# Experts started on 16 early slots inside the attention block

### Which function is being tuned?

```python
h = tok(x, gamma, beta, W, b)                       # 128 x 169 x 128
h = h + attn(layernorm(h), Wq, Wv, Wk)              # sigmoid q, k, v; masked softmax per image
t = layernorm(h)
probs = softmax(t @ Ws + bs)                        # 8 experts
route, share = argmax(probs), max(probs)
h = h + share * (gelu(t @ W1[route] + b1[route]) @ W2[route] + b2[route])
```

### What does the change do?

The batches of attention become 11, the last of three steps. After the batch that ends at step 25 the plan counts the rows placed so far and builds a table of 16 slots that are full by then; the final count leaves these out and makes a second table of the other 76 slots. The experts' code moves into attention's block: its step 0 stands behind attention's step 43, and its buffers lie in columns of `hnT` (the normalised tokens) that attention has passed. The 16 slots are loaded once their rows are scattered. The final count, the second table and the packed words stand in VectorE's expert steps 6 to 10, and the padding is stored after the 16 loads, all from SyncE's queue. Slots in flight go from 8 to 16, the loop body from 8 to 16 steps, the straight steps ahead of it from 8 to 28, and the ring of output rows from 4 to 8.

```diff
-BATCH_SIZES = [2, 3, 5, 5, 5, 5, 5, 4, 3, 3, 2, 1]
+BATCH_SIZES = [2, 3, 5, 5, 5, 5, 5, 4, 3, 3, 3]
 BATCHES = [(sum(BATCH_SIZES[:i]), n) for i, n in enumerate(BATCH_SIZES)]
 RING = 15
+EARLY_BATCH = 5
+EARLY_SLOTS = 16
...
-SLOT_UNROLL = 8
-RUN = SLOT_UNROLL + 2
-WORDS = SLOTS - RUN + 1
-OUT_RING = 4
+SLOT_UNROLL = 16
+LATER = SLOTS - EARLY_SLOTS
+RUN = 10
+WORDS = LATER - RUN + 1
+OUT_RING = 8
+HALVES = 4
...
-        STEPS = TRIPLES + 5
+        STEPS = TRIPLES + 4
+        COUNT_AT = sum(BATCH_SIZES[:EARLY_BATCH + 1]) + 4
+        COLUMNS_AT, ROW_AT, TABLE_AT, SHARES_AT = COUNT_AT + 1, COUNT_AT + 2, COUNT_AT + 3, COUNT_AT + 6
+        EXPERTS_AT = TRIPLES
+        LAST_RUN = kept.run[len(BATCHES) % 2][0:SLOTS, :]
...
-                plan.sync(sp)
+                load_rows = experts.loader(sp)
+                sp.wait_ge(plan.s_early, 1)
+                sp.wait_ge(s_xhi, experts.over)
+                sp.wait_ge(s_xlo, experts.over)
+                for b in range(EARLY_BATCH - 3, EARLY_BATCH + 1):
+                    sp.wait_ge(s_sc[b % 4], scattered(b))
+                for j in range(EARLY_SLOTS):
+                    load_rows(0, j)
+                plan.fill(sp)
+                for b in range(len(BATCHES) - 4, len(BATCHES)):
+                    sp.wait_ge(s_sc[b % 4], scattered(b))
+                experts.load_later(sp, load_rows)
...
+                experts.gpsimd(pool)
...
@@ ScalarE, at the end of attention's steps @@
+                    if n >= EXPERTS_AT:
+                        experts.peeled(experts_step, n - EXPERTS_AT)
+                experts.rest(act, experts_step, STEPS - EXPERTS_AT)
...
@@ VectorE, in attention's steps @@
+                    if n == TABLE_AT:
+                        plan.early_table(dve)
...
+                    if n == COUNT_AT:
+                        plan.early_count(dve, kept.run[(EARLY_BATCH + 1) % 2][0:SLOTS, :])
+                    if n == COLUMNS_AT:
+                        plan.early_columns(dve)
+                    if n == SHARES_AT:
+                        plan.early_shares(dve)
+                    if n >= EXPERTS_AT:
+                        experts.peeled(experts_step, n - EXPERTS_AT)
+                experts.rest(dve, experts_step, STEPS - EXPERTS_AT)
...
@@ TensorE, in attention's steps @@
+                    if n == ROW_AT:
+                        plan.early_row_of_columns(pe)
+                    if n >= EXPERTS_AT:
+                        experts.peeled(experts_step, n - EXPERTS_AT)
+                experts.rest(pe, experts_step, STEPS - EXPERTS_AT, load_words)
...
@@ class Plan @@
+        def slots_of(dve, run, more):
+
+            link(dve, nc.vector.tensor_tensor(f[:, 0, :], run, c[:, C_RUN0:C_RUN0 + EXPERTS], ALU.subtract))
+            link(dve, nc.vector.tensor_scalar(f[:, 1, :], f[:, 0, :], float(more), None, ALU.add))
+            link(dve, nc.vector.tensor_copy(n_i[:, 0, :], f[:, 1, :]))
+            link(dve, nc.vector.tensor_scalar(n_i[:, 1, :], n_i[:, 0, :], int(np.log2(SLOT)), None, ALU.arith_shift_right))
+            link(dve, nc.vector.tensor_copy(f[:, 2, :], n_i[:, 1, :]))
+
+        def columns(dve):
+
+            link(dve, nc.vector.tensor_tensor(nle[:, :, :], le[:, :, :], f[:, 2, :].unsqueeze(1).broadcast_to(sq), ALU.mult))
+            link(dve, nc.vector.tensor_reduce(f[:, 3, :], nle[:, :, :], AX.X, ALU.add))
+            link(dve, nc.vector.tensor_tensor(ge[:, :], f[:, 3, :], s.broadcast_to([SLOTS, EXPERTS]), ALU.is_le))
+            nc.vector.tensor_reduce(sl[:, 0:1], ge[:, :], AX.X, ALU.add)
+            link(dve, nc.vector.tensor_tensor(gd[:, :], ge[:, :], f[:, 4, :], ALU.mult))
+            nc.vector.tensor_scalar(sl[:, 1:2], sl[:, 0:1], float(EXPERTS - 1), None, ALU.min)
+            link(dve, nc.vector.tensor_reduce(sl[:, 2:3], gd[:, :], AX.X, ALU.add))
+            link(dve, nc.vector.scalar_tensor_tensor(out=sl[:, 3:4], in0=s, scalar=float(SLOT), in1=sl[:, 2:3],
+                                                     op0=ALU.mult, op1=ALU.add))
...
+            slots_of(dve, run, 0)
...
+        def early_table(dve):
+            dve.wait_ge(s_early_row, 1)
+            nc.vector.tensor_copy(table[:, 0:2, 0:EARLY_SLOTS], early_ps.rearrange("p (n s) -> p n s", n=2)).then_inc(s_early, 1)
+
+        def count(dve, run):
+
+            nc.vector.tensor_copy(run_i[:, :], run[0:1, :]).then_inc(s_counted, 1)
+            slots_of(dve, run, SLOT - 1)
...
+        def later_table(dve):
             dve.wait_ge(s_row, 1)
-            link(nc.vector.tensor_copy(xs[:, 0, :], row_ps[0:1, 0:SLOTS]))
-            nc.vector.tensor_copy(table[:, 0:2, :].rearrange("p n s -> p (n s)"), row_ps[0:1, 0:2 * SLOTS])
+            link(dve, nc.vector.tensor_copy(xs[:, 0, :], later_ps[:, 0:LATER]))
+            nc.vector.tensor_copy(table[:, 0:2, EARLY_SLOTS:], later_ps.rearrange("p (n s) -> p n s", n=2)).then_inc(s_later, 1)
...
+        def fill(sp):
+
+            rows = kept.by_expert
+            sp.wait_ge(s_pad, 2)
+            sp.dma_start(rows[DUMMY:DUMMY + SLOT, :].rearrange("(p k) c -> p k c", k=2), pad[:, :, :]).then_inc(s_fill, 16)
+            sp.wait_ge(s_counted, 1)
+            for x in range(EXPERTS):
+                at = sp.value_load(run_i[0:1, x:x + 1], min_val=0, max_val=DUMMY - SLOT)
+                sp.dma_start(rows[bass.ds(at, SLOT), :].rearrange("(p k) c -> p k c", k=2), pad[:, :, :]).then_inc(s_fill, 16)
+            sp.wait_ge(s_fill, 16 * (EXPERTS + 1))
...
@@ class Experts @@
+    PEEL = 28
+    COUNT, JUMPS, COLUMNS, ROW, WORDS_AT = 6, 7, 8, 9, 10
...
+        self.pay = cut(SLOT_UNROLL * 2 * PAY).rearrange("p (j k c) -> p j k c", k=2, c=PAY)
+        self.xn = cut(2 * 2 * D).rearrange("p (j k c) -> p j k c", k=2, c=D)
+        self.g = cut(2 * FC * SLOT).rearrange("p (j c x) -> p j c x", c=FC, x=SLOT)
+        self.o = cut(OUT_RING * 2 * D).rearrange("p (j k c) -> p j k c", k=2, c=D)
+        self.xh, self.xl = (cut(2 * SLOT, F16).rearrange("p (j x) -> p j x", x=SLOT) for _ in range(2))
+        self.gh, self.gl = (cut(HALVES * FC * SLOT, F16).rearrange("p (j c x) -> p j c x", c=FC, x=SLOT) for _ in range(2))
+
+        self.over = -(-used // TRIPLE)
+
+        b = kept.banks
+        self.t_ps, self.up_ps, self.down_ps = b[0:2], [(b[2], b[3]), (b[4], b[6])], (b[5], b[7])
...
+    def rest(self, eng, step, first, round_begins=lambda i: None):
+
+        for n in range(first, self.PEEL):
+            self.peeled(step, n)
+        loops = (SLOTS - self.PEEL) // SLOT_UNROLL
+        with eng.Fori(0, loops) as i:
+            round_begins(i)
+            for j in range(self.PEEL, self.PEEL + SLOT_UNROLL):
+                step(i, j, lambda lag: True)
+        for n in range(self.PEEL + SLOT_UNROLL * loops, SLOTS + self.LAST):
+            step(loops, n - SLOT_UNROLL * loops, lambda lag, n=n: n - lag < SLOTS)
...
+    def load_later(self, sp, load):
+        sp.wait_ge(self.plan.s_later, 1)
+        with sp.Fori(0, SLOTS // SLOT_UNROLL - 1) as i:
+            for j in range(SLOT_UNROLL, 2 * SLOT_UNROLL):
+                load(i, j)
+        for j in range(SLOT_UNROLL, SLOT_UNROLL + SLOTS % SLOT_UNROLL):
+            load(SLOTS // SLOT_UNROLL - 1, j)
...
+        def step(i, j, live):
+            peeled = isinstance(i, int) and i == 0
+            if live(0):
+                normalise(i, j)
+            if live(1):
+                low(i, j - 1)
+            if peeled and j == self.COUNT:
+                plan.count(dve, last_run)
+            if peeled and j == self.JUMPS:
+                plan.jumps(dve)
+            if peeled and j == self.COLUMNS:
+                plan.later_columns(dve)
+            if live(3):
+                gelu_low(i, j - 3)
+            if peeled and j == self.ROW:
+                plan.later_table(dve)
+            if live(4):
+                finish(i, j - 4)
+            if peeled and j == self.WORDS_AT:
+                plan.words(dve)
...
+        def load_words(i):
+
+            if words[0] is None:
+                pe.wait_ge(plan.s_words, 1)
+            for half in range(2):
+                at = self.PEEL - self.LAST + 8 * half - EARLY_SLOTS
+                words[half] = pe.value_load(table[0:1, 2, bass.ds(SLOT_UNROLL * i + at, 1)], min_val=0,
+                                            max_val=EXPERTS ** RUN - 1)
+
+        def expert_of(i, j):
+            if isinstance(i, int):
+                return self.expert(pe, SLOT_UNROLL * i + j)
+            half, k = divmod(j - self.PEEL + self.LAST, 8)
+            if half == 2 or half == 1 and k < 2:
+                half, k = half - 1, k + 8
+            return (words[half] >> 3 * k) & (EXPERTS - 1)
...
+        def step(i, j, live):
+            peeled = isinstance(i, int) and i == 0
+            if live(1):
+                if peeled and j == self.ROW + 1:
+                    pe.wait_ge(plan.s_later, 1)
+                transposes(i, j - 1)
+            if live(2):
+                up(i, j - 2, expert_of(i, j - 2))
```

(164 more changed lines are left out.)

373 lines of the change are left out of this document (148 added, 225 removed).

### Where does the old version spend its time?

One profiled execution on the slowest core, in us unless ns is written; L12 is line 12 of the kernel. 1 busy time (PEld: TensorE's weight loads), 2 busy tenths in 40 slices (PEclk: granted clock), 3 DMA queues, 4 the chain that ended last, 5 costly groups with the idle time before them and its releaser, 6 DMA issues. The chain is left out here.

```text
span 889.9 us, 26612 instructions
## 1 busy us (share of the span) xinstructions
PE 788.2 (89%) x7918; PEld 720.6 (81%) x7931; DVE 679.3 (76%) x2565; ACT 628.5 (71%) x1382; POOL 552.5 (62%) x660
## 2 busy tenths in 40 slices
PE   3789999998699999999999996089999999999993
PEld 2779999997488888888889885069999999999973
DVE  5889999999578576675666678268888888888872
ACT  1868999998655556665655552068888888998882
POOL 3749999998103517447455676526666666666654
PEclk9899999999699999999999998589999999999997
DMA  8979889892214223333322221222333323233320
GB/s 349 415 294 347 301 323 326 284 333 110 92 39 139 64 66 110 103 92 89 89 79 69 80 84 47 96 68 82 86 84 87 85 75 87 81 89 86 88 64 4
DMA packets 71642, 121.98 MB, mean 137 GB/s; under 512 B 11890, under 2 KB 59467, under 8 KB 68744
## 3 DMA queue, kind: packets, MB, share of 16 engines
q1 hardware_dynamic: 58568, 97.55, 33.1%
q0 software_dynamic: 12416, 22.87, 7.9%
q10 hardware_dynamic: 576, 0.54, 0.2%
HBM read 85.86 MB, written 36.12 MB: 137 GB/s over the span
## 5 line engine op out<-in xcount | busy, mean ns | idle before, releaser
L913 POOL DMA_INDIRECT rows_by_expert<-attn_payload,attn_row_index x171 | 170.4, 997 | 174.9 <-DVE attn_row_index L1188 125.5
L1551 POOL DMA_INDIRECT out<-ffn_out_rows,ffn_rows x184 | 193.8, 1053 | 115.3 <-DVE ffn_x_n L1612 79.5
L1580 ACT ACTIVATE ffn_gelu<-bank,b_sb 128x256 f32<-128x256 f32 x368 | 144.0, 482 | 2.6 <-PE bank L1681 2.6
L688 PE MATMUL bank<-tok_scaled_weights,tok_x_row 128*128 128x128 f32 x1192 | 140.7, 275 | 0.8 <-ACT tok_scaled_weights L358 0.3
L688 PEld LDWEIGHTS bank<-tok_scaled_weights,tok_x_row 128*128 128x128 f32 x1192 | 138.7, 192 | 2.1 <-DVE tok_scaled_weights L602 1.1
L1697 PE MATMUL bank<-w_hi,ffn_gelu_hi 128*128 x736 | 131.0, 219 | 0.0
L1699 PE MATMUL bank<-w_hi,ffn_gelu_lo 128*128 x736 | 130.2, 219 | 0.0
L1629 DVE TENSOR_TENSOR ffn_gelu_lo<-ffn_gelu,ffn_gelu_hi 128x1024 f16<-128x1024 f32 x92 | 112.8, 1226 | 22.8 <-ACT ffn_gelu_hi L1591 20.7
L1698 PE MATMUL bank<-w_lo,ffn_gelu_hi 128*128 x736 | 130.1, 219 | 0.1
L446 POOL TENSOR_SCALAR tok_scaled_weights<-tok_w,tok_gamma 128x128 f32<-128x128 f32 x169 | 115.0, 693 | 13.4 <-PE bank L673 9.5
L358 ACT ACTIVATE tok_scaled_weights<-tok_w,tok_gamma 128x128 f32<-128x128 f32 x358 | 113.7, 397 | 2.9 <-PE bank L688 2.8
(11 more groups left out here) (214 smaller groups left out, 2028.0 us busy)
## 6 DMA issues: line engine op xcount, KB each, us to landing
tok_x_row<-x_tiles SPq DMA_DIRECT2D x11, 3328.0 KB, 12.3
ffn_rows<-rows_by_expert SPq DMA_DIRECT2D x92, 132.0 KB, 2.2
h_rows<-tok_h_row SPq DMA_DIRECT2D x13, 832.0 KB, 12.5
hnT<-x_img SPq DMA_DIRECT2D x7, 1352.0 KB, 17.1
attn_h_in<-h_rows SPq DMA_DIRECT2D x42, 192.0 KB
attn_w_ffn_f<-w SPq DMA_DIRECT2D x8, 512.0 KB, 3.8
tok_x_row<-x_tiles SPq DMA_DIRECT2D x2, 1536.0 KB, 31.3
out<-ffn_out_rows,ffn_rows POOLq DMA_INDIRECT x184
```

The lines of the kernel that those rows point to most:

```text
L688: last = nc.tensor.matmul(o, tile(t, k), wg[:, t % 4, k, :], start=False, stop=k == TILES_IN - 1 and i == n - 1)
L913: nc.gpsimd.indirect_dma_start(out=kept.by_expert[:, :], out_offset=bass.IndirectOffsetOnAxis(ap=idx[0:rows, b % 4, TILES * j + k:TILES * ...
L1551: nc.gpsimd.indirect_dma_start(out=out[:, :], out_offset=bass.IndirectOffsetOnAxis(ap=pay[:, j % SLOT_UNROLL, k, D + 3:D + 4].bitcast(I32) ...
L1580: last = nc.scalar.activation(g[:, j % 2, c, :], up_ps[j % 2][c // 2][:, c % 2 * SLOT:(c % 2 + 1) * SLOT], ACT.Gelu, bias=kept.b1[:, bass. ...
```

### What were the times without the change?

| | |
|---|---|
| time, median of 3 (lowest to highest) | 891.39 us (891.37 to 891.57) |
| time of the profiled execution | 891.76 us |
| its span in the profile | 889.9 us |
| TensorE busy, matmuls | 788.2 us (89%) |
| VectorE busy | 679.3 us (76%) |
| ScalarE busy | 628.5 us (71%) |
| GpSimd busy | 552.5 us (62%) |
| mean granted TensorE clock | 0.953 |

### What happened to the run time?

Faster: a run takes 1.3% less time than it did.

| | before | after |
|---|---|---|
| time, median (lowest to highest) | 891.38 us (889.85 to 891.57) | 879.10 us (877.75 to 880.12) |
| ratio of the times, 95% interval | | 0.9865 (0.9845 to 0.9886) |
| time of the profiled execution, its span | 891.76, 889.9 us | 878.11, 876.0 us |
| TensorE busy, matmuls | 788.2 us (89%) | 795.2 us (91%) |

What follows compares the result with a forecast made beforehand. The prediction took the gap from attention to experts to be bound by a serial chain, not work: 891.4 - 26.6 (earlier start) + 3.5 (plan) + 2 (interleaving, table switch, early table) = 870.3 us; predicted 870.5, range 865 to 877.

Steps and rivals of the forecast that it cites:

- The gap between attention and experts is a chain: Between last logits and first up product: serial chain, up product from 582.6 to 556, 26.6 us gained, almost one for one.
- Scatters, padding and final table fit beside 16 slots: At the experts' start: 16 slots are about 52 us of work, the scatters beside them need about 25 us more.
- The plan's chain costs 3.5 us: Expert steps 6 to 10: some 7 us of VectorE operations, 0.4 us spare a step, about 3.5 us reach TensorE.
- Interleaving, table switch and early table cost 2 us: Mixing expert and attention operations, ScalarE's table switch and the early table inside attention cost about 2 us.
- Twenty more straight steps with register loads and six fewer loop turns cancel: Experts: 28 straight steps for 8, with TensorE register loads, and 4 loop turns for 10 about cancel.
- The predicted rival: Experts: straight steps and 16-step body issue 0.3 us slower in each of 92 steps, 27 us, about 898; slower 0.04.

### Why was the prediction right in its first step and too high in its gain?

**The gap between attention and experts is a chain, and time taken out of it shortens the span: right.** The first normalise was put near 549 us and came at 548.45, the first up product near 556 and came at 555.26, against 579.70 and 582.56 before. At the first down product the kernel was 26.8 us ahead, and 26.6 had been put in the sum. Counted from the end of attention's last logits to the first down product it was 27.0 us (39.65 before, 12.65 after), and five variants of the kernel after took 12.6 to 12.8 us there too. That TensorE is fully busy before 545 us was not in the rows cited for it, which begin there; from 530 to 545 it is busy 14.31 of 15 us.

**Scatters, padding and final table fit beside 16 slots: right.** The last scatter starts at 572.9 us, the second table is written at 582.94, the last padding is issued at 578.2, and the first of the later slots is loaded from 584.4, while its down product begins only at 624.0. In none of the waits listed from 560 to 640 us is TensorE kept from work by the table.

**The plan's chain costs 3.5 us, since VectorE has only 0.4 us to spare in a step: off by its size.** The working did not give 3.5 either: 7 us of operations less 0.4 in each of five steps are 5. The six steps from slot 1 to slot 6 took together 0.8 us more than six of 3.8. It was cheap only because TensorE's steps were slow there. In the run whose straight steps take 2.99 us, two of them took 3.9 and 4.55, 2.5 us in all, a microsecond under the estimate.

**Interleaving, table switch and early table cost 2 us: about 0.5 us of that is seen**, the difference between 27.3 us at the first up product and 26.8 at the first down product. No run took the three apart.

**Twenty more straight steps with register loads and six fewer loop turns cancel: wrong, and this is the step that failed.** TensorE loads a slot's expert from the table in SBUF into a register twice in a straight step, and such a step takes 3.81 us where a loop step, which gets its expert by shifting a packed word, takes 2.99. Slots 0 to 24 therefore took 93.3 us instead of 76.9, 16.4 more; fewer turns and fewer straight steps at the end gave back 4.2. That is 12.2 us net where nothing was put in the sum, and 26.8 - 12.2 = 14.6 us is what was left at slot 88. The kernel before with 28 straight steps instead of 8, and nothing else changed, shows 14.5 of these 16.4 us and gives back 4.1; the plan beside the slots is in the rest. The predicted rival, that straight code and the longer body are issued more slowly in all 92 steps, was not it either: in the loop a step stayed at 2.99 us.

So the kernel gained 12.3 us because its experts start some 27 us earlier, and it gained no more because its straight steps lost 12 of them. The main cause of that loss is the loads of the experts into registers, as four runs show. With one load for all straight steps (their slots computed with the first one's expert) and 78 wait instructions ahead, which move the loop's code to a place where it is not fetched again at each turn, the kernel took 863.03 us, 16.1 less than the change, and its straight steps 2.99 us. (Without the 78 the straight steps took 2.99 us too, but the turns of the loop some 11 us instead of 4.6, and the kernel 883.65.) With one load a slot instead of two the straight steps took 3.13 us, though the kernel took 881.92, as its turns were dear in the same way. With the loads put into the loop as well, its steps took 3.90 us and the kernel 942.97. The kernel before with 28 straight steps instead of 8, and nothing else changed, took 901.48 us against 892.08 beside it.

The two loads are alike in themselves. In the trace of the kernel after the load instruction takes 0.30 us, the register instruction behind it 0.15, and from the start of the load to the instruction behind the two in TensorE's sequencer (the part that runs its register and wait instructions) it is 0.67 us ahead of the up product and 0.65 ahead of the down product (means of 16 steps). Taking one of them out shortened the step by as much, 0.68 us. With the other out as well the step fell by only 0.14 more, to 2.99 us, at which TensorE has no idle time left (in the loop it is busy 40.00 of 40 us). The numbers fit a step that is as long as the longer of the two, the sequencer's work or the matmuls. That account is not tested: no run took out the load ahead of the up product alone.

The number was in the trace of the kernel before. Its four straight steps at the end take 3.7 to 3.9 us at a granted clock of 1.00, beside 2.99 in the loop. The prediction named the extra steps and the loads but priced neither: it took an average of 3.3 us a step, in which both kinds, the turns and the fill are mixed.

The Trainium skill (page "Runtime: NRT & Kernel Launch", section "Instruction fetch mechanics") puts a load of a register at about 200 ns. By its figure two loads would cost an estimated 0.4 us a step, half of the 0.82 that these traces show; the trace decides, with 0.30 us for the load instruction alone. The same section calls runtime control flow expensive and says that kernels prefer full unrolling where possible for that reason among others. The branch was cheap here: a turn cost 1.7 us for 16 steps (4.60 + 3.08 against twice 2.99), while the 16 straight steps that could replace it would cost 16 x 0.82 = 13 us with their loads.

### What carries over to other kernels?

When a change moves work from a loop to straight code, or back, time one step of each kind in the trace first: kernels that peel a few steps already hold both. Count the register loads in a step, as each held TensorE's sequencer for some 0.66 us here: load a value that decides an address once and keep it in its register (worth 0.68 us a step), and where several are needed, load one packed word and shift it, as the loop does in 2.99 us a step. And when code grows or shrinks, look at the instruction queue and at the steps over the loop's branch before judging an experiment: here the place of the loop's code was worth more than the thing under test.

### What was not expected of the hardware?

The same loop, 16 steps long on TensorE, is kept between turns in one place and fetched again at each turn in another. With 552 fewer instructions ahead of it, each of its turns took some 11 us instead of 4.6, with 6.15 us of waiting for issue at one, and the instruction queue moved nine packets from one turn to the next (0.15 MB). 78 wait instructions more at the kernel's start brought the turns back to 4.6 us and the kernel from 883.65 to 863.03 us. The Trainium skill (the same page and section) states that TensorE's instruction memory holds 2048 instructions and is refilled in blocks of 16 KiB, 256 instructions. The traces agree on the block: TensorE's recorded instructions, the loop's body counted once, are 11,215 in the kernel before, 13,707 in the kernel after and 13,233 with the 78 waits, that is 43.8, 53.5 and 51.7 times 256, and the instruction queue moved 43, 53 and 51 packets of 16 KB.

By the traces' counts the loop of the other four runs stands, against the kernel after, 552, 474 and 72 instructions earlier and 40 later. Taken modulo 256 that is 40 earlier (fetched again), 38 later (kept), 72 earlier (fetched again, turns of 9.8 to 10.2 us) and 40 later (kept, 4.56 to 4.65 us). The body of these loops has 1,631 recorded instructions, 6.4 blocks, so it lies in seven blocks or in eight. All five places fit a block boundary less than 40 instructions ahead of the loop of the kernel after: there and later the body lies in seven blocks, and where it begins before the boundary in eight. The nine packets would then be these eight and the one behind them, one more than fit into 2048 instructions. That is an inference from the places and counts; no run moved the loop of the kernel after back and nothing else.
